# Reordering the patch rows, widening the token rows and rewriting the image maximum in a token-pooling transformer layer

## The edit

Three things. The rows of `patches` are ordered plane first: row 9 x plane + tap instead of 12 x tap + plane; one transfer, which brings the twelve planes of a tap, then writes every ninth partition instead of twelve adjacent ones, and the convolution's weights and the mask `keep` follow that order. The token features lie in 128 rows instead of 64: the second half begins at row 64 instead of 32, so the matrices `mb`, `cTb` and `ctb` are twice as tall, with rows of zeros between. The image maximum takes one matmul: the column of the partitions' maxima, repeated 128 times by a zero stride, is multiplied with the identity, which gives the whole row in every partition; one VectorE reduction then gives the negative maximum there. The score gets one more column, of zeros, which replaces the min(.., 0). The second matmul, the reduction of one row and the small operation that read it are gone, and the negative maximum is taken at group 16 instead of 17.

```diff
--- before.py
+++ after.py
@@ -27,8 +27,8 @@
 ONES_PAIR = float(np.array([0x3F803F80], np.uint32).view(np.float32)[0])
 NF = 13
 NSUM = 5
-ROWS = 64
-HALF = 32
+ROWS = 128
+HALF = 64
 ONE_ROW = 24
 CROWS = P
 
@@ -44,10 +44,10 @@
 
 BY_DVE = (5, 12, 30, 42, 47, 49, 50)
 BATCH = 8
-PE_AT = dict(t2=0, t3=2, total=5, t1=7, top=10, spread=14, router=18, qk=(12, 16), out=(22, 29), h=31, scores=(34, 39, 42, 45),
+PE_AT = dict(t2=0, t3=2, total=5, t1=7, top=10, router=18, qk=(12, 16), out=(22, 29), h=31, scores=(34, 39, 42, 45),
              sums=(53, 54, 55, 56), experts=(20, 25, 30, 35, 40, 46, 51, 56), prep=(12, 22, 34))
 ACT_AT = dict(ct2=2, xt=5, ct1=11, router=23, elu=(14, 19), gate=(25, 31), e=26, scores=(38, 41, 45, 49))
-DVE_AT = dict(copy=2, keep=9, pmax=6, top=13, negm=17, router1=22, router2=24, elu=(18, 24), gated=(29, 34), h1=36,
+DVE_AT = dict(copy=2, keep=9, pmax=6, negm=16, router1=22, router2=24, elu=(18, 24), gated=(29, 34), h1=36,
               aggregate=42, y=61, mix=(26, 27, 31, 32, 35, 36, 40, 41, 46, 47, 51, 52, 56, 57, 62, 63), prep=(8, 16,
               28, 40))
 
@@ -55,7 +55,7 @@
 def constants():
 
     keep = np.ones((KROWS, 2), np.float32)
-    q3 = np.array([(r % PLANES) >= 9 for r in range(TAPS * PLANES)] + [False, True])
+    q3 = np.array([(r // TAPS) >= 9 for r in range(TAPS * PLANES)] + [False, True])
     keep[:, 0] = ~q3
     keep[:, 1] = q3
     sel = np.zeros((P, NSUM), np.float32)
@@ -132,15 +132,13 @@
     xin = sb("xin", [P, 2, C, W], F32)
     xs = sb("xs", [P, 2, 9, PW], BF16)
     xres = sb("xres", [P, C, W], F32)
-    score = sb("score", [P, 2, W], F32)
+    score = sb("score", [P, 2, W + 1], F32)
     term = sb("term", [P, C, W], F32)
     feat = sb("feat", [P, 2, 4, W], F32)
     fres = sb("fres", [P, 4, W], F32)
     fs = sb("fs", [P, 2, 32, W], BF16)
     pmax = sb("pmax", [P, 2], F32)
-    negtop = sb("negtop", [1, 2], F32)
     identf = sb("identf", [P, P], F32)
-    ones1 = sb("ones1", [1, P], F32)
     negm = sb("negm", [P, 2], F32)
     onehot = sb("onehot", [P, RING, 2, S], BF16)
     negmx = sb("negmx", [P, RING, 2], F32)
@@ -182,8 +180,6 @@
     score_ready = sem("score_ready")
     pmax_ready = sem("pmax_ready")
     top_row = sem("top_row")
-    top_ready = sem("top_ready")
-    top_spread = sem("top_spread")
     negm_ready = sem("negm_ready")
     enm_ready = sem("enm_ready")
     placed = sem("placed")
@@ -219,7 +215,7 @@
             off = (j // 3) * PW + j % 3
             for s in range(PIECES):
                 lo, hi = s * H * PW // PIECES, (s + 1) * H * PW // PIECES
-                sp.dma_start(patches[j * PLANES:(j + 1) * PLANES, par, lo:hi],
+                sp.dma_start(patches[j:TAPS * PLANES:TAPS, par, lo:hi],
                              pad_d[par, :, off + lo:off + hi]).then_inc(patches_in[par], 16)
 
     def sp_constants(sp):
@@ -262,7 +258,7 @@
         need(pool, e_ready, b - 1)
         step(pool.tensor_tensor(term[:, :, :], X, scw[:, :].unsqueeze(2).to_broadcast([P, C, W]), ALU.mult))
         step(pool.tensor_tensor(term[:, 0], term[:, 0], term[:, 1], ALU.add))
-        pool.tensor_tensor(score[:, par], term[:, 0], term[:, 2], ALU.add).then_inc(score_ready, 1)
+        pool.tensor_tensor(score[:, par, 0:W], term[:, 0], term[:, 2], ALU.add).then_inc(score_ready, 1)
 
         need(pool, patches_in[par], n * (16 * TAPS * PIECES))
         step(pool.tensor_tensor(x1, X, zeros(C), ALU.add))
@@ -289,7 +285,7 @@
     def pool_init(pool):
         pool.memset(zrow[:, :], 0.0).then_inc(pool_init_done, 1)
         pool.memset(zero[:, :], 0.0).then_inc(pool_init_done, 1)
-        pool.memset(ones1[:, :], 1.0).then_inc(pool_init_done, 1)
+        pool.memset(score[:, :, W:W + 1], 0.0).then_inc(pool_init_done, 1)
         for p in range(2):
             pool.memset(xs[:, p], 0.0).then_inc(pool_init_done, 1)
             pool.memset(fs[:, p, 12:13], 1.0).then_inc(pool_init_done, 1)
@@ -353,12 +349,7 @@
 
         pe.wait_ge(pmax_ready, b + 1)
         need(pe, tot_copied, 2 * kept)
-        pe.matmul(tot[0:1, 0:P], pmax[:, par:par + 1], identf[:, :], start=True, stop=True).then_inc(top_row, 1)
-
-    def pe_spread(pe, b, par):
-
-        pe.wait_ge(top_ready, b + 1)
-        pe.matmul(tot[:, P:P + 1], ones1[:, :], negtop[:, par:par + 1], start=True, stop=True).then_inc(top_spread, 1)
+        pe.matmul(tot[:, 0:P], pmax[:, par:par + 1].to_broadcast([P, P]), identf[:, :], start=True, stop=True).then_inc(top_row, 1)
 
     def pe_group(pe, i, par, k, more):
 
@@ -378,7 +369,6 @@
         pe.wait_ge(consts_in, 112)
         pe.wait_ge(pool_init_done, 9)
         pe_top(pe, 0, 0, 0)
-        pe_spread(pe, 0, 0)
         pe.wait_ge(conv_w_ready, 1)
         pe.wait_ge(patches_in[0], 16 * TAPS * PIECES)
         for k in range(LAG):
@@ -389,16 +379,11 @@
         dve.wait_ge(score_ready, b + 1)
         dve.tensor_reduce(pmax[:, par:par + 1], score[:, par], AX.X, ALU.max).then_inc(pmax_ready, 1)
 
-    def dve_top(dve, b, par):
+    def dve_negm(dve, b, par):
 
         dve.wait_ge(top_row, b + 1)
-        dve.tensor_reduce(negtop[:, par:par + 1], tot[0:1, 0:P], AX.X, ALU.max, negate=True).then_inc(top_ready, 1)
-
-    def dve_negm(dve, b, par):
-
-        dve.wait_ge(top_spread, b + 1)
         need(dve, enm_ready, b - 1)
-        dve.tensor_scalar(negm[:, par:par + 1], tot[:, P:P + 1], 0.0, None, ALU.min).then_inc(negm_ready, 1)
+        dve.tensor_reduce(negm[:, par:par + 1], tot[:, 0:P], AX.X, ALU.max, negate=True).then_inc(negm_ready, 1)
 
     def dve_copy_acc(dve, b, par):
         dve.wait_ge(image_done, b + 1)
@@ -449,14 +434,13 @@
         step(dve.scalar_tensor_tensor(out=wA[0:K], in0=w1[0:K], scalar=keep[0:K, 0:1], in1=w3k[0:K], op0=ALU.mult, op1=ALU.add))
         dve.tensor_scalar(wB[0:K], w2[0:K], keep[0:K, 0:1], None, ALU.mult).then_inc(conv_w_ready, 1)
         dve_pmax(dve, 0, 0)
-        dve_top(dve, 0, 0)
         dve_negm(dve, 0, 0)
 
 
     def act_e(act, b, par):
         act.wait_ge(negm_ready, b + 1)
         need(act, placed, b - 1)
-        act.activation(feat[:, par, 0], score[:, par], ACT.Exp, bias=negm[:, par:par + 1]).then_inc(e_ready, 1)
+        act.activation(feat[:, par, 0], score[:, par, 0:W], ACT.Exp, bias=negm[:, par:par + 1]).then_inc(e_ready, 1)
         act.activation(enm[:, par:par + 1], negm[0:SC, par:par + 1], ACT.Exp).then_inc(enm_ready, 1)
 
     def act_group(act, b, k):
@@ -471,8 +455,8 @@
 
     return dict(sp_constants=sp_constants, sp_start=sp_start, sp_load_x=sp_load_x, sp_patches=sp_patches,
                 ones_odd=ones_odd, pool_init=pool_init, pool_ones=pool_ones, pool_split=pool_split, pool_features=pool_features,
-                pe_start=pe_start, pe_group=pe_group, pe_top=pe_top, pe_spread=pe_spread, negm_ready=negm_ready, pe_total=pe_total,
-                dve_start=dve_start, dve_pmax=dve_pmax, dve_top=dve_top, dve_negm=dve_negm, dve_copy_acc=dve_copy_acc, dve_keep=dve_keep,
+                pe_start=pe_start, pe_group=pe_group, pe_top=pe_top, negm_ready=negm_ready, pe_total=pe_total,
+                dve_start=dve_start, dve_pmax=dve_pmax, dve_negm=dve_negm, dve_copy_acc=dve_copy_acc, dve_keep=dve_keep,
                 dve_group=dve_group, act_e=act_e, act_group=act_group,
                 enm=enm, sums=sums, tot_copied=tot_copied, enm_ready=enm_ready, placed=placed,
                 t2_done=t2_done, ct=ct, zu=zu)
@@ -1096,8 +1080,6 @@
                     g["pe_total"](pe, b - 1, 1 - par)
                 if more and k == PE_AT["top"]:
                     g["pe_top"](pe, b + 1, 1 - par, kept)
-                if more and k == PE_AT["spread"]:
-                    g["pe_spread"](pe, b + 1, 1 - par)
                 if does[4] and k == PE_AT["router"]:
                     pe.wait_ge(g["negm_ready"], b + 2 if r is None else min(r + 2, B))
                     t["pe_router"](pe, b - 4, par, kept)
@@ -1156,8 +1138,6 @@
                     g["dve_keep"](dve, b - 1, 1 - par)
                 if more and k == DVE_AT["pmax"]:
                     g["dve_pmax"](dve, b + 1, 1 - par)
-                if more and k == DVE_AT["top"]:
-                    g["dve_top"](dve, b + 1, 1 - par)
                 if more and k == DVE_AT["negm"]:
                     g["dve_negm"](dve, b + 1, 1 - par)
                 if does[4] and k == DVE_AT["router1"]:
@@ -1235,10 +1215,10 @@
 def layout(given):
 
     keep, sel, ident, tri, place, parts = constants()
-    w = given["L0_tok_conv_w"].transpose(2, 3, 1, 0).reshape(TAPS, 1, C, S)
+    w = given["L0_tok_conv_w"].transpose(1, 2, 3, 0).reshape(1, C, TAPS, S)
     arrays = {
         "x": given["x"],
-        "conv_w108": np.broadcast_to(w, (TAPS, PLANES // C, C, S)).reshape(TAPS * PLANES, S),
+        "conv_w108": np.broadcast_to(w, (PLANES // C, C, TAPS, S)).reshape(TAPS * PLANES, S),
         "conv_b": given["L0_tok_conv_b"],
         "score_w": given["L0_tok_score_w"],
         "embed_w": given["L0_tok_embed_w"],
```

## The computation

```python
logits = conv(img, conv_w, 'SAME') + conv_b               # 128 images, 196 x 128 x 128
labels = argmax(logits, axis=1)
masks  = labels == seg_ids                                # 196 masks
masked = img[:, None] * masks[:, :, None]
attn   = softmax(einsum('bschw,c->bshw', masked, score_w) over the pixels)
pooled = einsum('bschw,bshw->bsc', masked, attn)
h = (pooled @ embed_w + embed_b) * present                # 128 x 196 x 192
h = h + linear_attention(layernorm(h)) @ Wo * sigmoid(layernorm(h) @ Wg)
h = h + top2_of_8_experts(layernorm(h))
```

## Baseline

| | |
|---|---|
| time, median of 3 runs | 7507.04 us (7502.29 to 7545.87) |
| the profiled execution: its own time, its span | 7530.55 us, 7528.8 us |
| granted TensorE clock, mean | 0.966 |
| TensorE matmuls busy | 6787.7 us (90%) |
| VectorE busy | 6095.1 us (81%) |
| ScalarE busy | 5525.9 us (73%) |
| GpSimd busy | 2928.3 us (39%) |
| DMA queue q1 | 393435 packets, 558.28 MB, 59.5% of 16 engines |
| chain that ended last | PE 38%, issue 19%, DVE 13%, ACT 11%, DMA 10%, SPq 5%, POOL 3% |

### Its profile

One profiled execution on the slowest core, in us unless ns is written; L12 is line 12 of the kernel. 1 busy time (PEld: TensorE's weight loads), 2 busy tenths in 40 slices (PEclk: granted clock), 3 DMA queues, 4 the chain that ended last, 5 costly groups with the idle time before them and its releaser, 6 DMA issues.

```text
span 7528.8 us, 207258 instructions
## 1 busy us (share of the span) xinstructions
PE 6787.7 (90%) x63018; PEld 5358.6 (71%) x63018; DVE 6095.1 (81%) x15011; ACT 5525.9 (73%) x16385; POOL 2928.3 (39%) x5791
## 2 busy tenths in 40 slices
PE   5899989989899999998999999999999999999998
PEld 4677777777777777777777777777777777777775
DVE  6788878878788888887888888888888888888885
ACT  4777777777777777777777777777777777777773
POOL 3334433434334334343433333343434333333432
PEclk9999999999999999999999999999999999999999
DMA  6665666566656665665666556656666665666561
GB/s 85 79 80 75 77 80 76 75 77 78 77 75 77 80 77 75 80 79 76 78 78 80 76 75 80 78 75 80 78 77 78 75 82 74 78 80 78 74 80 16
DMA packets 394706, 574.00 MB, mean 76 GB/s; under 512 B 260968, under 2 KB 338138, under 8 KB 338139
## 3 DMA queue, kind: packets, MB, share of 16 engines
q1 hardware_dynamic: 393435, 558.28, 59.5%
HBM read 487.62 MB, written 70.40 MB: 74 GB/s over the span
## 4 chain that ended last, share of the span: by engine, by line
PE 38%; issue 19%; DVE 13%; ACT 11%; DMA 10%; SPq 5%; POOL 3%; DVEq 1%; ACTq 0%; POOLq 0%
PE psum L327 10%; ACT onehot L468 10%; PE psum L977 9%; PE psum L328 7%; DMA patches<-planes_pad 7%; DVE negmx L419 7%; PE psum L339 5%; SPq L222 5%; DMA planes_pad<-xs 2%; PE psum L812 2%; ACT expx L794 1%; DVE onehot L423 1%; DMA xin<-in_x 1%; DVE mixb L995 1%; DVE qk L799 1%
## 5 line engine op out<-in xcount | busy, mean ns | idle before, releaser
L468 ACT ACTIVATE onehot<-psum,negmx 128x196 bf16<-128x196 f32 x14592 | 5108.5, 454 | 1453.4 <-DVE negmx L419 1395.7
L419 DVE TENSOR_REDUCE negmx<-psum 128x2 f32<-128x392 f32 (+1 forms) x8320 | 4313.8, 552 | 937.4 <-PE psum L328 903.5
L327 PE MATMUL psum<-wA,patches 128*128 128x196 bf16 x16384 | 3467.6, 266 | 473.8 <-DMA patches<-planes_pad 208.8
L328 PE MATMUL psum<-wB,patches 128*128 128x196 bf16 x16384 | 3280.1, 255 | 12.9 <-issue 12.9
L327 PEld LDWEIGHTS psum<-wA,patches 128*128 128x128 bf16 x16384 | 2509.5, 153 | 991.4 <-ACT onehot L468 436.7
L328 PEld LDWEIGHTS psum<-wB,patches 128*128 128x128 bf16 x16384 | 2581.6, 158 | 186.7 <-issue 183.9
L977 PE MATMUL psum<-wff,xT 128*98 128x384 f32 x4096 | 1534.4, 496 | 93.7 <-issue 52.1
L1002 POOL TENSOR_TENSOR outb<-mixa,mixb 98x192 f32<-98x192 f32 x256 | 201.9, 789 | 2472.3 <-DVE mixb L995 2466.2
L977 PEld LDWEIGHTS psum<-wff,xT 128*98 128x98 f32 x4096 | 597.7, 166 | 466.0 <-issue 385.0
L339 PE MATMUL psum<-onehot,fs 128*32 128x196 bf16 x16384 | 813.4, 304 | 11.5 <-issue 9.4
L339 PEld LDWEIGHTS psum<-onehot,fs 128*32 128x32 bf16 x16384 | 606.3, 223 | 151.1 <-issue 27.9
(11 more groups left out here) (168 smaller groups left out, 6283.2 us busy)
## 6 DMA issues: line engine op xcount, KB each, us to landing
patches<-planes_pad SPq DMA_DIRECT2D x4608, 97.5 KB
planes_pad<-xs SPq DMA_DIRECT2D x128, 292.5 KB, 5.1
xin<-in_x SPq DMA_DIRECT2D x128, 192.0 KB, 27.3
out<-outb SPq DMA_DIRECT2D x128, 147.0 KB
planes_pad<-xs SPq DMA_DIRECT2D x128, 97.5 KB, 5.4
wff<-in_expert_wT SPq DMA_DIRECT2D x2, 576.0 KB
wqk<-in_Wq SPq DMA_DIRECT2D x1, 192.0 KB
wqk<-in_Wk SPq DMA_DIRECT2D x1, 192.0 KB
```

The costliest lines, as they stand in the source:

```text
L327: pe.matmul(out, tap_rows[par][:, :, w], wA[:, :], start=True, stop=False, skip_group_check=True)
L328: mm = pe.matmul(out, tap_rows[par][:, :, w], wB[:, :], start=False, stop=True, skip_group_check=True)
L419: dve.tensor_reduce(negmx[:, k % RING, 0:m], src, AX.X, ALU.max, negate=True).then_inc(max_ready, 1)
L468: hot = act.activation(onehot[:, k % RING, t], logits[k % SLOTS][:, t * S:(t + 1) * S], ACT.Exp, bias=negmx[:, k % RING, t:t + 1])
```

## Forecast, written ahead of the run

The prediction took TensorE (90% busy) as the bound, and the patch transfers at image boundaries. Waits of 200 us, clock 100 and first wait some 25 made 325 us saved; it forecast 7200 us, range 7040 to 7450.

## On the chip

New time over old: 0.9545, so faster.

The changed kernel takes 7174.53 us, the median of 4 runs (7170.85 to 7182.29), against 7511.26 us of the kernel before (4 runs, 7502.29 to 7545.87). The ratio is 0.9545, 95% interval 0.9513 to 0.9577: 337 us less, beside a forecast of 7200 us.

What follows compares the result with a forecast made beforehand.

Steps and rivals of the forecast that it cites:

- the first wait: TensorE's 40.7 us wait for the patches before the first image; some 25 us of it was to go.
- the maximum: Image maximum: dropping a reduction and a wait, against a wider second reduction, saves at most 40 us, mostly off the path.
- adjacent rows are the brake: Patch transfers: rows in twelve adjacent partitions slow them to 88 GB/s; nine apart they should land many microseconds sooner.
- The waits at the end of a pair of images: TensorE's waits for patches, about 3.1 us in each pair of images, were to go: 200 us.
- The clock: Granted clock of 0.59 for 4 us behind each pair's wait; most of the fall goes, 64 x 1.6 = 100 us.
- Tens of microseconds taken back by TensorE's other waits: TensorE's other waits, for ScalarE above all, may take back some tens of microseconds of the gain.
- The token rows: The 128 token rows alter partitions, not columns, so they were to change nothing.
- strongest way to the other side: Scattered patch rows land later, not sooner: 4 us more at each of 128 boundaries, 8,020 us; slower given 0.07.

## Afterwards

### Why the prediction was right

**The main cause.** The twelve rows that a patch transfer writes no longer lie in adjacent partitions. With the order of the patch rows changed alone, the kernel went from 7489.99 to 7224.35 us (ratio 0.9654, 0.9624 to 0.9683). A packet of 8320 bytes takes 480 ns instead of 1178, an image's patches land 27.7 us after their first packet instead of 40.8, and TensorE's waits for them fall from 241.4 us in 68 waits to 26.2 us in one. The forecast gave this cause and 7200 us; 7174.53 were measured. That the two are so close is in part luck, since the first wait gave less than its term and the maximum more.

**That adjacent rows are the brake** was inferred in the forecast from two stretches: twelve of sixteen engines busy at 88 GB/s, and 150 GB/s while the planes' store ran out of all partitions. The runs bear it out. Rows two apart for eight of the nine taps took 7177.72 us with packets of 472 ns, and with adjacent rows issued at half the pace the packets stayed at 1173 ns and the ratio at 0.9972. So it is neither the issue at half the pace nor a wide step. What the forecast did not see is that adjacent rows slow only transfers that follow one another: the packets of an image's first transfer took 476 ns in the kernel before, those of the second 674 and those of the third 1228. The Trainium skill (SBUF — State Buffer, "Door 1: the DMA port swizzle") says that four neighbouring partitions share a port, and gives 27.2 GB/s for a port. Its figures give, as an estimate, 3 x 27.2 = 82 GB/s and 4 x 8320 bytes / 27.2 GB/s = 1.22 us a packet for twelve adjacent rows; 88 GB/s and 1.18 us were measured, within 8% of that, so the trace agrees for a stream of such transfers. For one row on a port (rows nine apart) the same estimate is 0.31 us and for two (rows two apart) 0.61 us; 0.48 and 0.47 were measured, and 0.48 for a first transfer into adjacent rows. So something else sets the packet's time there, which no run here shows.

**The waits at the end of a pair of images, put at 200 us**, were sized rightly: 241.4 - 40.7 = 200.7 us are gone. **The first wait, put at 25 us,** was sized too large: it fell by 14.5 (40.7 to 26.2 us). The landing no longer follows the last issue by 27 us, but the issue itself takes 26.8 us instead of 16.2, since one now lasts 0.70 us and not 0.36; the stage gained 13 us, not 25.

**The clock, put at 100 us.** The forecast said that most of the clock's fall goes, and that was too much. By the mean granted clock (0.966 of 7528.8 us, 0.979 of 7169.1) the time at half speed (1.2 GHz) went from (1 - 0.966) x 2 x 7528.8 = 512 us to 301 us: 211 us less, worth about half of it, 105 us. So the term was right, but 59% of the slow time stays, and 65 falls of the clock out of 100: TensorE pauses at the turn of the loop, once in two images, 2.56 us in the one shown, and the granted clock in the 4 us behind is 0.50. The Trainium skill (Runtime: NRT & Kernel Launch, "Instruction fetch mechanics") says that a taken branch whose target is not at hand makes the engine wait for its instructions; the pause at every turn of the loop, in which the profile shows nothing else waited for before the change, agrees with that, and each of the 59 such pauses after the change ends 1.3 to 2.1 us after a 16384-byte instruction load has ended.

**Tens of microseconds taken back by TensorE's other waits** came about, as far as the terms can tell. In the comparison of the new row order alone, the kernel before had a mean clock of 0.971 in its median run of 7489.99 us, so 434 us at half speed, and the new order 0.983 of about 7224 us, so 246 us. By the terms above 200 + (434 - 246) / 2 + 16 = 310 us should have gone, and 266 did: some 40 us came back. Its matmuls waited 289.4 us for ScalarE at the first matmul of a column, 116.0 before. The waits there that the profile could not name fell from 129.9 to 8.7 us, so 121 of the 173 us may be the pause at the turn of the loop under another name, which leaves some 50.

**The maximum, put at 40 us at most and mostly off the path,** was the term that was read wrongly. With the maximum in its old five steps the otherwise changed kernel took 7218.37 us, so the single matmul is worth about 44. After the change VectorE is on the chain for 17% instead of 13%, and of the 72 us of its work and waits that the single matmul saves, 44 show. The forecast weighed the steps by the path of the kernel before. That the patches hid them there is argued: no run changed the maximum alone in that kernel.

**The parts do not add up.** With the patch rows in the old order the shorter maximum and the wider token rows together cost 119 us (7608.86 against 7489.99, ratio 1.0173, 1.0121 to 1.0226), where with the new order they bring about 50. The forecast put none of this in. In that kernel TensorE stood 149.3 us, in 65 pauses of up to 4.3 us, in front of matmuls that waited for nothing, and the mean clock fell to 0.954. Of the 52 over 1.4 us, 51 end 1.3 to 2.1 us after an instruction load of 16384 bytes has ended, and these loads take 1.85 us at the median, against 1.09 in the pauses at the loop's turn of the changed kernel. So late instructions are very likely what TensorE waits for; that the crowded DMA engines delay them is argued, not shown, and why it strikes this kernel more than the one before stays open.

**The token rows, put at nothing,** held beside the new patch rows: 7224.35 us with the new patch rows alone, 7218.37 with the wider token rows too, with intervals that overlap. The forecast's strongest way to the other side, rows that land later, did not come about: they land 13 us sooner.

### What to carry to other kernels

Where a transfer into few partitions moves far less than the engines can while they look busy, look at where its rows lie: here a step of two or of nine partitions, at no byte more or less, cut a packet from 1178 to 472 or 480 ns. It is the stream of transfers into the same few partitions that is slow, so look at more than the first one. Weigh a small step by the path of the kernel that will be, not by that of the one that is: the maximum's steps, forecast as mostly off the path, were worth 44 us once the patches landed early. Parts of a change can also hang together: two of these three lost 119 us without the third. And a wait that ends at the turn of a loop may take only part of the clock's fall with it, if another pause stands beside it.

### What the runs showed of the hardware that was not expected

A transfer of the same twelve rows and bytes takes 0.70 us to issue with a step between the partitions, two or nine alike, and 0.36 us into adjacent ones; so the stage of 36 issues takes 26.8 us and is now bound by the issue and not by the engines, which are 0.49 busy in it. The load of the next image (192 KB), queued behind the patches, lands 2.5 us after its issue instead of 27.3. And TensorE can stop for 3.85 us inside a run of matmuls whose operands are all there, while adjacent rows are being written, with a 16384-byte instruction load of 1.92 us in it; with rows apart no such pause was seen at these matmuls.
